# Group sums of squares shared between GpSimd and VectorE, a six-block spiking update and a doubled tail transpose

### What does this kernel compute?

```python
# x: (32, 32, 32, 192), all float32
x = x + moe(gn(x))        # 4 experts of 48 hidden units, top 2 of them, erf-GELU, for all tokens
x = x + spiking(gn(x))    # 192 -> 768 -> 192

def gn(v, G=32, eps=1e-05):       # 32 groups of 6 channels, statistics over one image
    g = v.reshape(B, H, W, G, C // G)
    m = mean(g, axis=(1, 2, 4)); s = var(g, axis=(1, 2, 4))
    return ((g - m) / sqrt(s + eps)).reshape(v.shape)

def lif_multistep(x):             # the images are the time steps
    def step(v, xt):
        v = v + (xt - v) / 2
        s = (v >= 1)
        return v * (1 - s), s
# spiking: h = x @ W1.T + b1; s1 = lif(h); y = s1 @ W2.T + b2; s2 = lif(y)
```

### Which lines change?

Three things change.

1. GpSimd adds tile halves of the squares as it does with x1 (four tiles to two, twice, then both together), after the adds of x1. VectorE reduces two tiles of sums of squares instead of eight tiles of squares, together with the sums of x1, in slot 3 (slot 0 in the last iteration) instead of slots 8 and 0. TensorE's product over the partitions is one instead of two.
2. Except in the last three groups, the spiking update takes six blocks per instruction instead of three, in slot 6 for a group's first image and in slot 0 of the next iteration for its second.
3. TensorE transposes the last 128 channels of the own tile as well, ahead of the tail of 64, so that the tail lies in both halves of the partitions; ScalarE's passes over the tail cover 128 partitions, and VectorE's subtraction of the tail reads and writes the same partitions.

```diff
-CHAIN_AT = (((0, 4), (0, 7)), ((0, 6), (1, 0)))
+CHAIN_AT = ((0, 6), (1, 0))
...
         for n in range(count):
-            for h in range(2):
-                put("chain", at, places["chain"][h][n], (q, h, n))
+            if from_last < 0:
+                put("chain", at, CHAIN_AT[n], (q, 0, 2, n))
+            else:
+                for h in range(2):
+                    put("chain", at, places["chain"][h][n], (q, h, h + 1, n))
...
-                for h in range(2):
-                    last = nc.tensor.matmul(misc_ps[:, 0:2 * GROUPS], ones[:],
-                                            sums2[:, h, :, :].rearrange("p k g -> p (k g)"), start=h == 0, stop=h == 1)
-                last.then_inc(gn2_done, 1)
+                nc.tensor.matmul(misc_ps[:, 0:2 * GROUPS], ones[:], sums2[:].rearrange("p k g -> p (k g)"),
+                                 start=True, stop=True).then_inc(gn2_done, 1)
...
                 nc.tensor.transpose(misc_ps[:, 0:P], x1[:, 0, 0:P], ident[:])
+                nc.tensor.transpose(misc_ps[:, P:2 * P], x1[:, 0, C - P:C], ident[:])
                 nc.tensor.transpose(misc_ps[0:TAIL, P:2 * P], x1[:, 0, P:C], ident[:]).then_inc(x1T_written, 1)
...
-                act.wait_ge(sums_ready, t)
+                act.wait_ge(halves_ready, t)
...
-                nc.scalar.activation(x1T_tail[q % T_RING][:, n, :], misc_ps[0:TAIL, P:2 * P], ACT.Identity).then_inc(x1T_ready, 1)
+                nc.scalar.activation(x1T_tail[q % T_RING][:, n, :], misc_ps[:, P:2 * P], ACT.Identity).then_inc(x1T_ready, 1)
...
-            def sums_of_squares(t, h):
-
-                dve.wait_ge(squared, 2 * t + h + 1)
+            def sums_over_tiles(t):
+                dve.wait_ge(halves_ready, t + 1)
                 dve.wait_ge(gn2_done, t)
-                tiles = slice(PAIRS * h, PAIRS * h + PAIRS)
-                nc.vector.tensor_reduce(sums2[:, h, 1, :], squares[:, tiles, :].rearrange("p j (g c) -> p g j c", g=GROUPS),
+                nc.vector.tensor_reduce(sums2[:, 1, :], square_halves[:, 0:2, :].rearrange("p j (g c) -> p g j c", g=GROUPS),
                                         AX.XY, ALU.add)
-
-            def sums_of_values(t):
-                dve.wait_ge(halves_ready, t + 1)
-                nc.vector.tensor_reduce(sums2[:, 0, 0, :], halves[:, 0:2, :].rearrange("p j (g c) -> p g j c", g=GROUPS),
+                nc.vector.tensor_reduce(sums2[:, 0, :], halves[:, 0:2, :].rearrange("p j (g c) -> p g j c", g=GROUPS),
                                         AX.XY, ALU.add).then_inc(sums_ready, 1)
...
-                nc.vector.tensor_tensor(x1n_tail[TAIL:P, cols], tail, x1n_tail[0:TAIL, cols].bitcast(F32),
+                nc.vector.tensor_tensor(x1n_tail[TAIL:P, cols], tail[TAIL:P], x1n_tail[TAIL:P, cols].bitcast(F32),
                                         ALU.subtract).then_inc(lo_ready, 1)
...
-                blocks = slice(HALF_M * h, HALF_M * h + HALF_M)
+                blocks = slice(HALF_M * begin, HALF_M * end)
...
-                    if slot == 0 and summed:
-                        sums_of_squares(s, 1)
-                        sums_of_values(s)
...
+                    if slot == (3 if i <= T else 0) and summed:
+                        sums_over_tiles(s)
...
-                    if slot == 8 and added:
-                        sums_of_squares(t, 0)
...
-                nc.gpsimd.tensor_tensor(halves[:, 0:2, :], halves[:, 0:2, :], halves[:, 2:4, :], ALU.add)\
-                    .then_inc(halves_ready, 1)
+                nc.gpsimd.tensor_tensor(halves[:, 0:2, :], halves[:, 0:2, :], halves[:, 2:4, :], ALU.add)
+                for h in range(2):
+                    pool.wait_ge(squared, 2 * t + h + 1)
+                    nc.gpsimd.tensor_tensor(square_halves[:, 2 * h:2 * h + 2, :], squares[:, PAIRS * h:PAIRS * h + 2, :],
+                                            squares[:, PAIRS * h + 2:PAIRS * h + 4, :], ALU.add)
+                fence()
+                nc.gpsimd.tensor_tensor(square_halves[:, 0:2, :], square_halves[:, 0:2, :], square_halves[:, 2:4, :],
+                                        ALU.add).then_inc(halves_ready, 1)
```

More of the change, by code:

```diff
@@ L66, in put @@
         plan[kind].setdefault((at + place[0], place[1]), []).append(piece)
-    usual = dict(high=HIGH_AT, low=LOW_AT, lif1=LIF1_AT, chain=CHAIN_AT, lif2=LIF2_AT, second=SECOND_AT)
+    usual = dict(high=HIGH_AT, low=LOW_AT, lif1=LIF1_AT, lif2=LIF2_AT, second=SECOND_AT)
     for q, (first, count) in enumerate(groups):
@@ L174, in spiking_moe_kernel @@
         halves = sb("halves", [P, TILES // 2, C])
-        sums2 = sb("sums2", [P, 2, 2, GROUPS])
+        square_halves = sb("square_halves", [P, TILES // 2, C])
+        sums2 = sb("sums2", [P, 2, GROUPS])
         picked2 = sb("picked2", [P, 2, 2, GROUPS])
@@ L186, in spiking_moe_kernel @@
         x1T_main = [sb(f"x1T_main{r}", [P, LONGEST, P]) for r in range(T_RING)]
-        x1T_tail = [sb(f"x1T_tail{r}", [TAIL, LONGEST, P]) for r in range(T_RING)]
+        x1T_tail = [sb(f"x1T_tail{r}", [P, LONGEST, P]) for r in range(T_RING)]
         x1n_hi = sb("x1n_hi", [P, LONGEST * P], F32R)
@@ L551, in normalize_own @@
                 for g, values in enumerate((x1T_main[q % T_RING], x1T_tail[q % T_RING])):
-                    rows = values.shape[0]
                     last = nc.scalar.activation(values[:, n, :], values[:, n, :], ACT.Identity,
-                                                bias=shift2[0:rows, g:g + 1], scale=rstd2[0:rows, g:g + 1])
+                                                bias=shift2[:, g:g + 1], scale=rstd2[:, g:g + 1])
                 last.then_inc(normed, 1)
@@ L564, in high @@
                 nc.scalar.activation(x1n_hi[:, 0:P * count], main, ACT.Identity)
-                nc.scalar.activation(x1n_tail[0:TAIL, 0:P * count], tail, ACT.Identity).then_inc(hi_ready, 1)
+                nc.scalar.activation(x1n_tail[:, 0:P * count], tail, ACT.Identity).then_inc(hi_ready, 1)
             def potential_inputs(q, unit):
@@ L802, in residual, with chain_potentials, chain_spikes @@
                     .then_inc(x1_ready, 1)
-            def chain_potentials(q, h, n):
-                units = -(-HALF_M * (h + 1) // blocks_per_unit(groups[q][1], HALF_M))
+            def chain_potentials(q, begin, end, n):
+                units = -(-HALF_M * end // blocks_per_unit(groups[q][1], HALF_M))
                 dve.wait_ge(u1_ready, units_before[q] + units)
-                need(f"chain {h}")
-                blocks = slice(HALF_M * h, HALF_M * h + HALF_M)
+                for h in range(begin, end):
+                    need(f"chain {h}")
+                blocks = slice(HALF_M * begin, HALF_M * end)
                 u, v = u1[:, blocks, n, :], v1[:, blocks, :]
-                land(f"u1 {h}", nc.vector.scalar_tensor_tensor(u, v, 0.5, u, ALU.mult, ALU.add))
-            def chain_spikes(q, h, n):
+                land(f"u1 {begin}", nc.vector.scalar_tensor_tensor(u, v, 0.5, u, ALU.mult, ALU.add))
+            def chain_spikes(q, begin, end, n):
                 dve.wait_ge(lif2_done, lif2_before[q])
-                need(f"u1 {h}")
-                blocks = slice(HALF_M * h, HALF_M * h + HALF_M)
+                need(f"u1 {begin}")
+                blocks = slice(HALF_M * begin, HALF_M * end)
                 u, v = u1[:, blocks, n, :], v1[:, blocks, :]
-                land(f"chain {h}", nc.vector.scalar_tensor_tensor(v, u, 1.0, u, ALU.is_lt, ALU.mult))
-                nc.vector.tensor_scalar(spikes[:, blocks, n, :], u, 1.0, None, ALU.is_ge).then_inc(chain_done, 1)
+                land(f"chain {begin}", nc.vector.scalar_tensor_tensor(v, u, 1.0, u, ALU.is_lt, ALU.mult))
+                landed[f"chain {end - 1}"] = landed[f"chain {begin}"]
+                nc.vector.tensor_scalar(spikes[:, blocks, n, :], u, 1.0, None, ALU.is_ge).then_inc(chain_done, end - begin)
             def second_carry(q, n):
@@ L1027 @@
     mask[:C] = (group[:, None] == np.arange(GROUPS)[None, :]) / (per_group * H * W)
+    mask[C:] = mask[P:C]
     shared = {
```

### What does the profiler show before the change?

One profiled execution on the slowest core, in us unless ns is written; L12 is line 12 of the kernel. 1 busy time (PEld: TensorE's weight loads), 2 busy tenths in 40 slices (PEclk: granted clock), 3 DMA queues, 4 the chain that ended last, 5 costly groups with the idle time before them and its releaser, 6 DMA issues.

```text
span 601.0 us, 12033 instructions; the slowest of 8 cores (593.2 to 601.0 us)
## 1 busy us (share of the span) xinstructions
PE 558.7 (93%) x3614; PEld 535.9 (89%) x3614; DVE 546.2 (91%) x1863; ACT 367.3 (61%) x976; POOL 310.6 (52%) x492
## 2 busy tenths in 40 slices
PE   6779999999999999999989999999999999999985
PEld 6779998998989899898989899898989989899884
DVE  7558899999999999999999999999999999979875
ACT  2547764756767475766657476666747666675621
POOL 1337753666545355664535566554546665455410
PEclk8979999999999999999999999999999999999968
DMA  8913333333133343413333342323434331121000
GB/s 203 244 49 107 106 105 107 119 106 94 36 97 118 105 121 105 117 51 79 100 105 119 106 118 71 85 72 105 120 106 119 93 94 42 52 67 61 7 8 20
DMA packets 15739, 56.15 MB, mean 93 GB/s; under 512 B 2743, under 2 KB 8252, under 8 KB 12604
## 3 DMA queue, kind: packets, MB, share of 16 engines
q1 hardware_dynamic: 15676, 55.40, 32.4%
HBM read 52.25 MB, written 3.15 MB: 92 GB/s over the span
## 4 chain that ended last, share of the span: by engine, by line
issue 39%; POOL 35%; POOLq 13%; PE 5%; SPq 3%; DMA 2%; DVE 2%; ACT 0%; DVEq 0%; ACTq 0%
POOL mixed L978 21%; POOLq L942 13%; POOL halves L989 6%; POOL halves L992 5%; DMA xT<-x_cols 2%; PE f_ps L424 2%; SPq L310 2%; POOL shift L964 1%; POOL shift L956 1%; PE lif_ps L439 1%; PE t_ps L447 1%; SPq L299 0%; POOL w_parts L972 0%; SPq L289 0%; DVE bn L636 0%
## 5 line engine op out<-in xcount | busy, mean ns | idle before, releaser
L978 POOL TENSOR_TENSOR mixed<-gelu,mixed 128x192 f32<-128x192 f32 x256 | 136.6, 566 | 15.7 <-DVE mixed L788 15.3
L339 PE MATMUL f_ps<-fc_w,xT 96*128 96x196 f32 x512 | 128.9, 332 | 9.2 <-ACT gelu L510 7.2
L379 PE MATMUL f_ps<-fc_main,hT_main 128*128 128x192 f32 x512 | 130.6, 336 | 3.2 <-DVE x L801 2.9
L962 POOL TENSOR_TENSOR rstd<-var,minus_half 128x2 f32<-128x2 f32 x32 | 27.6, 864 | 202.0 <-DVE var L718 202.0
L341 PE MATMUL f_ps<-fc_w,xT 97*128 97x196 f32 x512 | 126.9, 328 | 0.0
L380 PE MATMUL f_ps<-fc_tail,hT_tail 68*128 68x192 f32 x512 | 126.4, 328 | 0.0
L339 PEld LDWEIGHTS f_ps<-fc_w,xT 96*128 96x128 f32 x512 | 89.4, 190 | 14.4 <-ACT gelu L510 12.1
L379 PEld LDWEIGHTS f_ps<-fc_main,hT_main 128*128 128x128 f32 x512 | 85.5, 191 | 6.9 <-issue 6.1
L380 PEld LDWEIGHTS f_ps<-fc_tail,hT_tail 68*128 68x128 f32 x512 | 91.6, 192 | 0.0
L341 PEld LDWEIGHTS f_ps<-fc_w,xT 97*128 97x128 f32 x512 | 91.0, 189 | 0.0
L636 DVE BATCH_NORM_STATS2 bn<-xT 96x6 f32<-96x512 f32 x128 | 79.8, 675 | 7.4 <-DMA xT<-x_cols 7.4
(11 more groups left out here) (108 smaller groups left out, 1166.6 us busy)
## 6 DMA issues: line engine op xcount, KB each, us to landing
xT<-x_cols SPq DMA_DIRECT2D x32, 768.0 KB, 7.4
xs<-x_rows SPq DMA_DIRECT2D x32, 768.0 KB, 4.7
out<-result SPq DMA_DIRECT2D x32, 96.0 KB, 4.3
w_raw<-w_t SPq DMA_DIRECT2D x1, 576.0 KB
u<-w_t SPq DMA_DIRECT2D x1, 384.0 KB
u<-w_t SPq DMA_DIRECT2D x2, 192.0 KB
fc_w<-fc_cat SPq DMA_DIRECT2D x2, 73.5 KB
fc_main<-fc_rows SPq DMA_DIRECT2D x1, 96.0 KB
```

Source lines behind the costliest of these rows:

```text
L339: nc.tensor.matmul(f1_out[p % 2][:, a, :], cols[0:CUT, 0, tile], fc1_w[0:CUT, 0, :], start=True, stop=False)
L379: nc.tensor.matmul(f2_out[p % 2][:, a, :], hT_main[:, tile], fc2_main[:], start=True, stop=False)
L978: last = nc.gpsimd.tensor_tensor(mixed[i % 2][:, j, 0:C].rearrange("p (e u) -> p e u", e=E), gelu[i % 2][:, j, :].rearrange("p (e u) -> p ...
```

### How long did it take before?

| | |
|---|---|
| time, median of 3 runs | 599.99 us (598.73 to 602.35) |
| span of the profiled execution, slowest core | 601.0 us |
| spans of the eight cores | 593.2 to 601.0 us |
| granted TensorE clock, mean of this core | 0.976 |
| TensorE busy (PE) | 558.7 us, 93% |
| VectorE busy (DVE) | 546.2 us, 91% |
| ScalarE busy (ACT) | 367.3 us, 61% |
| GpSimd busy (POOL) | 310.6 us, 52% |
| GpSimd idle until DVE var (L718) | 202.0 us in 32 waits |

### Faster or slower?

Slower: a run takes 11.0% more time than it did.

The change made the kernel slower by 11%: 669.7 us at the median beside 601.2 us, and the ratio of the undisturbed runs is 1.110 with an interval of 1.100 to 1.119. (In both sets some runs had the cores of one die at a lower clock; the ratio leaves them out.) The profiled execution has spans of 645.7 to 661.1 us over the cores, so the middle core went from about 595 to about 647 us.

A forecast was written before the change was run, and what follows sets the result against it. TensorE and VectorE together were taken to pace the steady part. Saving 0.7 us in each of 15 pairs, about 10 us, and adding 3 us at the end gave 600 - 10 + 3 = 593 us; predicted 592 us, between 584 and 603.

The forecast's parts named there:

- TensorE and VectorE pace the steady part: Steady part: TensorE busy 64.95 and VectorE 65.69 of 68 us; at most 3 us of TensorE's idling, 0.75 us per image, returns.
- About 2 us of VectorE's 16.5 us per image go: VectorE, per image: 1.3 us from reductions, half the tail subtraction's saving and 0.3 us of spiking-update start-ups.
- The tail subtraction: VectorE's subtraction of the tail: falls from 1.13 us to 0.41 us, the time of the same operation on x1n_lo.
- The ring over GpSimd: VectorE's route, GpSimd's mix, sums and squares, VectorE's sums again: new adds move the next aggregate's end from 324.7 to 326.1.
- the short interval: Between VectorE's aggregates, the one of each pair without spiking updates: grows by about 1.4 us.
- the long one: Between VectorE's aggregates, the one of each pair with all spiking updates: about 19.3 us, falls by 2.5 us.
- The six-block update saves 0.3 us per image: VectorE's spiking update: three start-ups fewer per image, an estimated 0.3 us.
- The last image pays 3 us: End of the kernel, without slack: squares pass through GpSimd one after the other, about 3 us more.
- The other side: GpSimd's adds 1.2 us or more, ring over 18 us, TensorE waiting for sums: 606 us; slower by over 0.5%: chance 0.15.

### Why was the prediction wrong?

The main cause of the 11%: the first part of the change makes TensorE's product for the second norm wait for work that is done late, GpSimd's new adds of the squares and VectorE's reductions, which now stand behind its spiking updates. With this part alone the kernel took 654.8 us beside 602.6 us; with it undone and the rest kept, 608.3 us. In each pair of images three things happen.

- In the interval without spiking updates VectorE waits 1.47 us for GpSimd's last add of the squares. From one aggregate of the channel statistics to the next it took 14.8 us before the change and 16.1 us with the change and the clock held up.
- In the interval with them VectorE takes 19.9 us, as before. TensorE's product used to stand 2.6 us ahead of the point at which the reductions now stand; now TensorE waits 3.3 us for them, 50.0 us in all.
- Behind these waits the granted clock is 0.50 for about 3 us, which makes the interval without spiking updates 17.5 us.

With products that nobody uses put into the wait, the clock stayed at 1.00 and the kernel took 633.5 us beside 669.7 us. So of some 66 us lost (the ratio of 1.110 at 602 us), about 31 us come without the clock and the rest is the clock's; on the middle core it is 31 and 21 us of 52.

The three engines form a ring: VectorE's scales, GpSimd's root, mix and adds, VectorE's reductions, TensorE's product, the next scales. With the product and the scales put a slot later the kernel took 687.1 us, and VectorE waited for GpSimd in all 32 images: there GpSimd's part of the ring was what bound. In the whole change GpSimd ends 0.26 us before VectorE comes to its reductions, so in the interval with TensorE's wait VectorE's own program is last, with GpSimd close behind as a second limit. With the first part alone GpSimd had ended 1.6 us earlier than VectorE, and without the adds 2.7 us earlier, and TensorE still waited 3.6 and 2.5 us. How the 31 us divide between the place of the reductions and the adds is known only by steps that are not independent (below).

Point by point:

- *TensorE and VectorE pace the steady part, and only 3 us in 68 us of TensorE's idling can come back.* Right as a bound on the gain. It led to the next error, for it counted what can be won and not how little slack there was to lose.
- *About 2 us of VectorE's 16.5 us per image go.* Wrong in its size: 0.64 us of busy time went (546.2 to 525.8 us over 32 images). The reductions did become as short as said (one of 0.54 us for two of 0.94 us). But other operations became longer beside GpSimd: an update of 192 elements rose from 0.36 to 0.74 us, the addition of the bias to the carry from 0.35 to 0.75 us, and the comparison that makes the 768 spikes took 0.95 us, 0.55 us in the kernel with only the first part undone (the three operations of a spiking update together 2.91 us and 2.67 us). "SBUF — State Buffer" of the Trainium skill, in "Who interferes with whom", names a shared pair of ports of VectorE and GpSimd and says that an operation of VectorE with both inputs in SBUF contends with GpSimd's reads; 1.15 us for a carry update of 0.35 us beside GpSimd's adds of x1 agrees.
- *The tail subtraction falls from 1.13 to 0.41 us.* It missed: 1.13 us after the change too, on equal partitions. The shift of partitions was not its price. It runs beside GpSimd's adds in both kernels, which may be the reason; no run isolates it.
- *The ring over GpSimd lengthens the short interval between VectorE's aggregates by 1.4 us, and the long one, with all the spiking updates, falls by 2.5 us.* The first half came true: the short one grew from 14.8 to 16.1 us while the clock was held up, and by 1.4 us more through the clock. The second half is the step that failed. The long one was 19.8 us before the change (not 19.3 us; a pair took 34.6 us and not 34.4 us) and 19.9 us after it. The ring was not worked out for it. There the mix took 6.5 us (4.7 us before) and the adds of x1 4.1 us, where the prediction's terms, taken from the short interval, were 4.0 and 3.6 us, and what VectorE saved in reductions it lost beside them. The adds of the squares are not what stretches the mix: it took 6.5 us without them too, 5.5 us with the first part of the change alone, and 5.0 to 5.7 us with only that part undone.
- *Nothing was said of where TensorE stood at slot 3.* Before the change its product was issued at 306.76 us, and VectorE reached slot 3 at 309.36 us. Moving the reductions there made TensorE wait for an engine that ran 2.6 us behind it. Without the adds of the squares the kernel still took 621.7 us, with 33.7 us of waits at the product, 2.5 us each. With the reductions in slot 0, still without these adds, it took 625.2 us: VectorE then waited for GpSimd's sums of x1, and TensorE 2.2 us at a time for the second layer behind the spiking update. Neither place is free: for slot 0 VectorE had to wait for GpSimd's mix and its adds of x1, for slot 3 TensorE had to wait for VectorE.
- *The clock.* It was left out of the sum. It added 21 us on the middle core and some 35 us on the slowest one.
- *The six-block update saves 0.3 us per image.* With this and the tail change alone the kernel took 608.3 us, 1.0% above the kernel before. The 0.3 us rested on no row, and the saving on VectorE was larger: the three operations of an update took 2.67 us in place of 3.45 us. But TensorE waited 17.9 us for VectorE at the second layer, 4.3 us before; that the longer pieces cause this is likely and was not tested apart from the tail change.
- *The last image pays 3 us.* From the end of VectorE's last x1 to the product it is 6.5 us after and 5.0 us before: 1.5 us, in the right direction.
- *The other side was named as adds of 1.2 us or more, a ring over 18 us and TensorE waiting for the sums, with 606 us.* In the main that is what happened, the time apart: only the first adds of x1 took over 1.2 us (1.29), those of the squares 1.01 to 1.09 us, and TensorE waited. But 3.3 us in each pair of images and the half clock behind it were not multiplied out.

The steps of the loss, each at the median, from 602 us: spiking update and tail 608 us; reductions made smaller and put in slot 3, without the adds, 622 us; adds of that size that nobody waits for 639 us; and the sums waiting for them, about 668 us (by the ratio). They are not independent: the first part alone took 655 us, which is 52 us of loss, and not the 60 us that the rest of the list adds up to.

### What carries over to other kernels?

Before work goes to an engine with idle time, follow its ring once round: what it waits for, what waits for it, and whether the idle time (here GpSimd's 202 us of waiting) lies in a place where the new work fits. Compare in the trace of before at what time each engine passes the point where two programs are to be tied together; here VectorE was 2.6 us behind TensorE, and TensorE's wait became 2.5 us without new adds and 3.3 us with them. In this kernel, which kept TensorE at 2.4 GHz, a wait of 3.3 us cost 1.3 us and more on top of its length.

### What did the runs show of the hardware?

- The longer TensorE's pause was, the more often the granted clock fell behind it. Behind 3.34 us it fell every time (11 of 11 between 140 and 526 us on the slowest core, to 0.50 for about 3 us, longer in the last two; on another core 1 of 12 such pauses had 1.00 behind it); behind 2.52 us, in the kernel without the adds, 8 times in 12; behind 2.2 us, with the reductions in slot 0, 3 times in 5 on one core between 240 and 390 us; behind 1.3 us, in the kernel with the first part undone, not at all from 128 to 536 us. No run varied the pause and nothing else.
- After the change GpSimd's mix took 0.69 us an instruction and before it 0.57 us, in the same program. The eight in a row took 3.98 and 4.68 us before and 4.03 and 6.52 us after, the longer ones beside VectorE's spiking updates. Both sides lose.
